# An adaLN block on one core: q, k and h1 finished in PSUM, the output bias as a matmul, modulation sums on VectorE

### Which function is being tuned?

```python
mod = (silu(c) @ wmod)                    # 512 -> 6 * 512: sa, ca, ga, sb, cb, gb
ga = sign(ga) * max(abs(ga), 0.25)        # sign(0) = 1; gb likewise
h = layernorm(x) * (1 + ca) + sa
q, k, v = split(h @ Wqkv + bqkv)
# for each chunk of tokens, with slope s per head:
scores  = (q k^T) * intra_decay           # exp(-s (i - j)), i >= j
o       = scores v + (q * exp(-s i)) S
S       = exp(-s * block) S + (k * exp(-s (block - j)))^T v
x = x + ga * (o @ Wout + bout)
h = layernorm(x) * (1 + cb) + sb
x = x + gb * ffn(h)                       # gelu(gate) * up, down
```

### What was edited?

- q, k (`qk_out`) and h1 (`modulate1`) are no longer written to SBUF by ScalarE but in place in their PSUM bank; the hi cast and the lo subtraction read them from there. A bank is free for the next tile after the lo subtraction, so `qk_tile` and `scores` wait for `qk_lo` where they waited for `qk_done`.
- The decayed q is made by VectorE from the PSUM tile, in tiles of 256 tokens; GpSimd's `decayed_q` is gone.
- The output bias is one more matmul ahead of each output projection; GpSimd's `add_bias` is gone.
- The LN1 transposes of a slot come after its projections, h1 of chunk n+3 is finished in slot n, and LN1 has two SBUF tiles where it had four. The LN2 transposes come first in a slot.
- The modulation columns are made as the gates are: a sum over the four row blocks on VectorE, and then four matmuls per piece.

```diff
@@ ScalarE
-                    ins = nc.scalar.activation(ht1[c][:, cols], B[5][:, cols], ACT.Identity,
+                    ins = nc.scalar.activation(B[5][:, cols], B[5][:, cols], ACT.Identity,
                                                bias=mcol[:, 0, 0, k:k + 1], scale=mcol[:, 0, 1, k:k + 1])
...
-                wait(act, qk_lo, v * 8 + i - 3)
-                nc.scalar.activation(qk_f[i % 4], B[i % 4][:, 0:UT], ACT.Identity, bias=bqk[:, i:i + 1],
+                tile = B[i % 4][:, 0:UT]
+                nc.scalar.activation(tile, tile, ACT.Identity, bias=bqk[:, i:i + 1],
                                      scale=1.0 / W_SCALE).then_inc(qk_done, 1)
...
+                if 4 <= n + 3 < NCH:
+                    modulate1(n + 3)
                 if n > 1:
...
                 att_hi(n)
-                if n + 4 < NCH:
-                    modulate1(n + 4)
@@ GpSimd
-                if n < NCH - 1:
-                    decayed_q(n + 1)
-                for m in ((0, 1, 2), (3, 4, 5), (6, 7))[n] if n < 3 else (n + 5,):
-                    if m < NCH:
-                        add_bias(m)
@@ VectorE
             def mod_sum(j):
 
                 dve.wait_ge(in_wmod[j % 2], 16 * (j // 2 + 1))
-                w, t = wm_in[j % 2], colsum[j // 5]
+                wait(dve, col_mm, (0, 0, 1, 2, 2, 3)[j])
+                wait(dve, mod_mm, (0, 0, 0, 0, 1, 1)[j])
+                w, t = wm_in[j % 2], colsum[j % 2]
...
             def split_qk(v, i):
...
+                tile = B[i % 4][:, 0:UT]
+                if i < KT:
+                    V.tensor_tensor(qd[v % 2][:, i, :].rearrange("p (c t) -> p c t", c=2),
+                                    tile.rearrange("p (c t) -> p c t", c=2),
+                                    qdec[:, i * C:(i + 1) * C].unsqueeze(1).to_broadcast([P, 2, C]),
+                                    ALU.mult).then_inc(qd_done, 1)
-                V.tensor_tensor(dstT[:, 1, i % KT, cols], qk_f[i % 4], dstT[:, 0, i % KT, cols],
+                V.tensor_tensor(dstT[:, 1, i % KT, cols], tile, dstT[:, 0, i % KT, cols],
                                 ALU.subtract).then_inc(qk_lo, 1)
...
             normalise1(1)
+            mod_sum(0)
+            mod_sum(1)
             wq_split(0, range(2))
             columns(0)
...
+            dve.wait_ge(exp_done, 6)
             split_qk(0, 0)
...
                 V.tensor_tensor(pr[:, :], low_banks, mask[:, :], ALU.mult).then_inc(pr_done, 1)
+                if 4 <= n + 3 < NCH:
+                    lo1(n + 3)
...
-                if n + 4 < NCH:
-                    lo1(n + 4)
-                if n == 2:
-                    mod_sum(5)
...
+                if n in (0, 1, 3):
+                    mod_sum((3, 4, 0, 5)[n])
@@ TensorE
             def mod_columns(j, ln):
 
-                pe.wait_ge(in_wmod[j % 2], 16 * (j // 2 + 1))
-                pe.wait_ge(silu_done, 1)
-                for q in range(KT):
-                    col = j % 3 * KT + q
-                    for k in range(KT):
-                        w = wm_in[j % 2][:, k, q * P:(q + 1) * P]
...
-                        ins = T_.matmul(B[(5, 7)[ln]][:, col:col + 1], w, sil[:, k:k + 1], start=(k == 0), stop=(k == KT - 1))
+                pe.wait_ge(colsum_done, j + 1)
+                for k in range(KT):
+                    w = colsum[j % 2][:, k * P:(k + 1) * P]
...
+                    ins = T_.matmul(B[(5, 7)[ln]][:, col:col + 1], w, ones[:, 0:1], start=True, stop=True)
                 ins.then_inc(col_mm, 1)
...
                 if i >= 4:
-                    pe.wait_ge(qk_done, v * 8 + i - 3)
+                    pe.wait_ge(qk_lo, v * 8 + i - 3)
...
+                T_.matmul(B[4], halves16[:, :], bias16, start=True, stop=False)
...
             def scores(n):
-                pe.wait_ge(qk_done, qk_tiles_before(n))
+                pe.wait_ge(qk_lo, qk_tiles_before(n))
...
             def state_update(n):
 
                 pe.wait_ge(kd_done, n + 1)
-                if 1 <= n + 3 < NCH:
-                    pe.wait_ge(hm_done[0], n + 2)
+                if n + 3 < NCH:
+                    pe.wait_ge(hlo_done[0], n + 2)
...
             def slot(n):
 
                 state = n < NCH - 1
+                if n > 1:
+                    if n == 2:
+                        pe.wait_ge(col_done, 2)
+                    if n == 5:
+                        pe.wait_ge(mod_row, 2)
+                    ln2(n - 2)
                 if state:
                     transpose_k(n)
                 scores(n)
-                if n == 0:
-                    mod_columns(3, 1)
-                if n > 1:
...
-                    ln2(n - 2)
...
                 read_out(n)
-                if n + 4 < NCH:
-                    pe.wait_ge(kv_done, n + 1)
-                    ln1(n + 4)
+                if n == 1:
+                    mod_columns(3, 1)
...
                 if n < NCH - 2:
                     v = n // 2 + 1
                     for i in (range(0, 6), range(6, 8))[n % 2]:
...
+                if n + 4 < NCH:
+                    pe.wait_ge(kv_done, n + 1)
+                    ln1(n + 4)
                 if n == 1:
                     mod_columns(4, 1)
```

More of the change, by code:

```diff
@@ L87, in adaln_block_kernel @@
         bga = wa[:, 17408:18432].bitcast(F32)
+        bias16 = wa[:, 16384:16384 + D]
         wb = sb("wb", [P, 2 * W_HALF], F16)
@@ L108, in adaln_block_kernel @@
         pr_rg = pr.rearrange("p (r g i) -> p r g i", r=R, g=KT)
-        qk_f = [pr[:, j * UT:(j + 1) * UT] for j in range(4)]
         gt = [pr[:, 2 * D:3 * D], pr[:, 3 * D:4 * D]]
@@ L120, in adaln_block_kernel @@
         kd = sb("kd", [P, D])
-        qd = sb("qd", [P, KT * C])
         att_hl = sb("att_hl", [P, 2, D], F16)
         ht1_all = sb("ht1", [P, GC * D])
-        ht1 = [ht1_all[:, c * D:(c + 1) * D] for c in range(GC)]
+        ht1 = [ht1_all[:, c * D:(c + 1) * D] for c in range(2)]
         wf = ht1_all[:, :]
+        qd_odd = sb("qd_odd", [P, KT * UT])
+        qd = [v.rearrange("p (g t) -> p g t", g=KT) for v in (ht1_all[:, 2 * D:4 * D], qd_odd[:, :])]
         ht2_all = sb("ht2", [P, 2 * D])
@@ L134, in adaln_block_kernel @@
         ones = sb("ones", [P, P])
+        halves16 = sb("halves16", [P, P], F16)
         dif = kd[:, 0:P].bitcast(I32)
@@ L187, in adaln_block_kernel @@
         lt_first, hm_first, hhi_first, hlo_first = (sem(n) for n in ("lt_first", "hm_first", "hhi_first", "hlo_first"))
-        mask_arg = sem("mask_arg")
+        mask_arg, bias_done = sem("mask_arg"), sem("bias_done")
         stats2_done, rstd2_done, norm2_done = (sem(n) for n in ("stats2_done", "rstd2_done", "norm2_done"))
@@ L275, in load_wmod @@
             def load_wmod(j):
-                wait(sp, *((col_mm, 0), (col_mm, 0), (col_mm, 1), (col_mm, 2), (colsum_done, 1), (col_mm, 3))[j])
+                wait(sp, colsum_done, j - 1)
                 sp.dma_start(wm_in[j % 2], wm[:, :, MODS.index(PIECES[j]), :]).then_inc(in_wmod[j % 2], 16)
@@ L382, in ln2_rstd @@
                 TT(rs, ve, epow, ALU.pow).then_inc(rstd2_done, 1)
-            def add_bias(m):
-                pool.wait_ge(norm1_done, m + 1)
-                TT(xrow(m), xrow(m), bga, ALU.add).then_inc(xb_done, 1)
             def token_sums(m):
@@ L432, in mask_cut @@
                 TT(m3, m3, ge.unsqueeze(1).to_broadcast([P, KT, C]), ALU.mult).then_inc(mask_done, 1)
[L434 to L440, removed]
             def state(n):
@@ L492, in _ @@
             ln1_rstd(4)
-            decayed_q(0)
-            pool.wait_ge(gates_done, 2)
             pool.wait_ge(sdec_done, 1)
@@ L553, in modulate1 @@
                 nc.scalar.copy(h1_hl[:, 0, :, c * C:(c + 1) * C],
-                               ht1[c].rearrange("p (k t) -> p k t", k=KT)).then_inc(hhi_done[0], 1)
+                               B[5].rearrange("p (k t) -> p k t", k=KT)).then_inc(hhi_done[0], 1)
             def modulate2(m):
@@ L600, in qk_out @@
                 act.wait_ge(qk_mm, v * 8 + i + 1)
-                wait(act, qk_lo, v * 8 + i - 3)
-                nc.scalar.activation(qk_f[i % 4], B[i % 4][:, 0:UT], ACT.Identity, bias=bqk[:, i:i + 1],
+                tile = B[i % 4][:, 0:UT]
+                nc.scalar.activation(tile, tile, ACT.Identity, bias=bqk[:, i:i + 1],
                                      scale=1.0 / W_SCALE).then_inc(qk_done, 1)
                 act.wait_ge(qk_done, v * 8 + i + 1)
-                nc.scalar.copy((qT, kT)[i // KT][:, 0, i % KT, v % 2 * UT:(v % 2 + 1) * UT], qk_f[i % 4]).then_inc(qk_hi, 1)
+                nc.scalar.copy((qT, kT)[i // KT][:, 0, i % KT, v % 2 * UT:(v % 2 + 1) * UT], tile).then_inc(qk_hi, 1)
             def pre_hi(i):
@@ L624, in _ @@
                 act.wait_ge(lt_first, k + 1)
-                h = ht1_all[:, k * D:k * D + UT]
-                nc.scalar.activation(h, B[k][:, 0:UT], ACT.Identity, bias=mcol[:, 0, 0, k:k + 1],
+                h = B[k][:, 0:UT]
+                nc.scalar.activation(h, h, ACT.Identity, bias=mcol[:, 0, 0, k:k + 1],
```

(93 more changed lines are left out.)

### What did one profiled run look like?

How to read it: one execution, slowest core, us unless ns; L and a number is a source line. 1 busy time by engine, 2 the same in 40 slices (tenths; PEclk the granted TensorE clock), 3 DMA queues, 4 the chain that set the end, 5 groups by cost and what they waited for, 6 DMA issues and landing times.

```text
span 1248.7 us, 26943 instructions
## 1 busy us (share of the span) xinstructions
PE 1205.8 (97%) x10718; PEld 884.3 (71%) x10718; DVE 945.6 (76%) x1349; ACT 593.8 (48%) x1083; POOL 414.4 (33%) x447
## 2 busy tenths in 40 slices
PE   6799989999899999999999999999999999999998
PEld 5577666566677777777777777777777777777775
DVE  4867888888688857876885788588668867885555
ACT  3544555554455444454544455354445444554433
POOL 2374477665434204411520242044105302520000
PEclk9888999999999999999999999999999999999999
DMA  9310101113111101100110011011101100100001
GB/s 330 126 35 2 36 20 46 49 48 125 60 30 40 35 1 34 43 25 18 34 34 19 21 48 34 1 35 35 35 18 34 34 17 18 44 7 1 35 34 67
DMA packets 26655, 53.24 MB, mean 43 GB/s; under 512 B 2496, under 2 KB 4544, under 8 KB 26304
## 3 DMA queue, kind: packets, MB, share of 16 engines
q1 hardware_dynamic: 26560, 51.93, 12.6%
HBM read 44.06 MB, written 7.86 MB: 42 GB/s over the span
## 4 chain that ended last, share of the span: by engine, by line
PE 84%; DVE 9%; POOL 3%; ACT 2%; issue 1%; DMA 1%; SPq 0%; POOLq 0%; ACTq 0%; DVEq 0%
PE banks L1274 46%; PE banks L1092 11%; PE banks L1093 11%; PE banks L1094 11%; PE banks L1079 2%; DVE wb L839 1%; DVE ht L812 1%; PE banks L1084 1%; DVE h L825 1%; DVE wa L819 1%; ACT hc L563 1%; PE banks L1214 1%; PE banks L1208 1%; DVE wb L868 1%; DMA h<-wmod 1%
## 5 line engine op out<-in xcount | busy, mean ns | idle before, releaser
L1274 PE MATMUL banks<-h,wa 128*128 (+1 forms) x2688 | 299.0, 273 | 3.2 <-DVE mp L1038 3.2
L1274 PE MATMUL banks<-h,wb 128*128 (+1 forms) x2688 | 298.8, 273 | 0.5 <-issue 0.5
L1274 PEld LDWEIGHTS banks<-h,wa 128*128 128x128 f16 x2688 | 262.9, 98 | 40.8 <-DVE mp L1038 3.5
L1274 PEld LDWEIGHTS banks<-h,wb 128*128 128x128 f16 x2688 | 262.7, 98 | 38.4 <-issue 1.4
L1026 DVE TENSOR_TENSOR banks<-banks,mp 128x512 f32<-128x512 f32 x64 | 44.7, 698 | 165.3 <-ACT mp L704 165.3
L1042 DVE TENSOR_TENSOR mp<-mp 128x512 f16<-128x512 f32 x128 | 152.7, 1219 | 3.6 <-ACT mp L730 0.3
L455 POOL TENSOR_TENSOR wb<-ht,wb 128x896 f16<-128x896 f32 (+1 forms) x48 | 85.0, 1792 | 137.7 <-ACT wb L619 137.7
L401 POOL TENSOR_TENSOR ht<-ht 128x256 f32<-128x256 f32 x28 | 20.3, 725 | 306.4 <-DVE ht L882 306.4
L713 ACT ACTIVATE mp<-banks 128x512 f32<-128x512 f32 x128 | 70.8, 597 | 100.7 <-DVE banks L1028 100.7
L1031 DVE SCALAR_TENSOR_TENSOR mp<-mp,banks 128x512 f32<-128x512 f32 x128 | 82.3, 684 | 46.4 <-ACT mp L713 46.4
L455 POOL TENSOR_TENSOR wa<-ht,wa 128x896 f16<-128x896 f32 (+1 forms) x40 | 69.2, 1749 | 104.0 <-ACT wa L619 104.0
(11 more groups left out here) (158 smaller groups left out, 1968.1 us busy)
## 6 DMA issues: line engine op xcount, KB each, us to landing
stage<-codes SPq DMA_DIRECT2D x48, 256.0 KB
stage<-scales SPq DMA_DIRECT2D x48, 256.0 KB
h<-wmod SPq DMA_DIRECT2D x6, 1024.0 KB, 7.4
xs<-x SPq DMA_DIRECT2D x8, 512.0 KB, 8.0
out<-xs SPq DMA_DIRECT2D x16, 256.0 KB, 2.2
wa<-w SPq DMA_DIRECT2D x1, 3584.0 KB, 13.0
h<-wqkv SPq DMA_DIRECT2D x3, 1024.0 KB, 11.0
w<-wb SPq DMA_DIRECT2D x4, 448.0 KB, 3.0
```

The lines of the kernel that those rows point to most:

```text
L1274: ins = T_.matmul(out_, w[ws], h[hs], start=start and m == 0 and th == 0 and k == 0, stop=False, skip_group_check=True)
```

### How fast was the old version?

| | us |
|---|---|
| median of 3 executions (1249.73 to 1252.79) | 1252.5 |
| the profiled execution, its own time | 1250.54 |
| its span in the profile | 1248.7 |
| TensorE busy in the span | 1205.8 (97%) |
| VectorE busy | 945.6 (76%) |
| ScalarE busy | 593.8 (48%) |
| GpSimd busy | 414.4 (33%) |
| GpSimd in the first 300 us: x plus bias (L387) | 29.1 |
| GpSimd in the first 300 us: decayed q (L439, L440) | 17.2 and 19.9 |

### What was expected?

A serial chain bounds the head to 60 us, then TensorE sets the pace at about 17 us a slot. Gains 5 + 10 + 6 less 3.4, about 17.5 us, give 1235 us, range 1224 to 1249.

### Did it help?

Run time went down by 1.7%.

The changed kernel takes 1231.38 us (median of 4 executions, 1227.49 to 1231.75) against 1252.51 us: a ratio of 0.9829 with a 95% interval of 0.9805 to 0.9853, 21.1 us less. The profiled execution took 1231.51 us, its span is 1229.7 us, 19.0 us under the span of before. First the page's busy times and clock of the changed kernel, then the same for before where they weren't shown (the clock line: tenths of full speed in 40 slices).

What follows compares the result with a forecast made beforehand.

Steps and rivals of the forecast that it cites:

- the term for the column matmuls in the slots: Slots 0 and 1: TensorE is nearly full, so its 10.7 us of column matmuls count whole, 10 us gained.
- the term for the order of the work and the relief of VectorE: Gaps before scores, up to 345 us: LN2 and LN1 transposes fill part of them, 6 us gained; VectorE loses stretched operations.
- the bias matmul: Added on TensorE: 16 times 0.215 us, a cost of 3.4 us.
- the 5.5 us wait ahead of slot 0: TensorE's gap before the scores of slot 0, claimed to mostly stay.
- The head: 0 to 60 us: sums bring columns about 7 us earlier, about 2 us go back waiting for decay exponentials, 5 us gained.
- The strongest way to the other side: Low-part split releases PSUM banks and scores: 1.5 to 2 us more waiting in 14 slots, 1258 us; slower 0.09.

Runs made afterwards that it cites:

- both reliefs undone: Changed kernel with q and k through SBUF tiles again and GpSimd again making the decayed q and adding the bias: 1237.65 us, ratio 0.9887.

### Why the forecast time was right and two of its terms were not

The prediction said 1235 us, 17.5 us gained; measured were 1231.4 us and 21.1 us. The direction and the range held, but the sum came near by luck: the term for the column matmuls in the slots was some 7 us too large, and the term for the order of the work and the relief of VectorE was too small by more than that (2.6 us with the bias matmul taken off, against 13.3 us).

**The main cause has three parts of like size.** Each was taken back alone in the changed kernel: with the column matmuls back it took 1240.6 us (9.2 us lost), with the old order of the slots (LN1's transposes ahead of the q/k projections, LN2's behind the scores) 1238.3 us (7.0 us), with q and k through SBUF and GpSimd's two jobs back together 1237.7 us (6.3 us, net of the bias matmuls and decay products that left with them). The three add up to 22.5 us, against 21.1 us gained in all; each of them carries an uncertainty of 3 to 4 us, so the near match of the sum shows little.

**The clock has a share in each part, and the prediction had no term for it.** In the kernel before TensorE stood idle for 5.5 us ahead of slot 0, and its granted clock was 0.50, the level of 1.2 GHz, from 53 to 68 us, though it was busy again from 56 us on (stretch, its length, busy us of the engines, then the granted clock):

```profile
56.00:68.00 12.00, 11.77 (x156) 10.73 (x160) 8.09 (x12) 2.69 (x5) 3.98 (x5) 0.50 0.27 83
```

From slot 0 to slot 3 the granted clock had a mean of 0.85 over 62.0 us before and of 0.97 over 54.2 us after. As an estimate from these rows, stretch times (1 - clock), the lower level took 9.3 us before and 1.6 us after, a difference as large as the 7.7 us by which that stretch got shorter; TensorE's idle time in it grew from 3.2 to 7.1 us, which about used up what the column matmuls gave back there. The prediction said that the 5.5 us wait ahead of slot 0 would mostly stay. It went. With the sums on VectorE as the only change to the kernel before it still took 5.2 us, and in every variant of the changed kernel it is gone or 1.6 us at most, so the sums did not remove it, and no run shows what did. The same stretch had a granted clock of 0.91 with the column matmuls back, 0.91 in the old order and 0.94 with both reliefs undone: by the same estimate 3.5, 3.5 and 1.8 us of the three losses are clock, and no run takes these apart.

**The head: forecast 5 us, measured about 6.** The prediction said that sums on VectorE would bring the columns about 7 us forward and that 2 us would go back to a wait for the decay exponentials. VectorE's first product of scores and mask, which marks the start of the slots, came 7.6 us earlier after the change; with the column matmuls back it came 6.2 us later again, and with the sums on VectorE as the only change to the kernel before it came 6.5 us earlier. The wait stands in VectorE's timeline after the change:

```profile
27.63 0.42 DVE L828 TENSOR_TENSOR ht<-banks,qdec 128x256 f32<-128x256 f32 x1 [2.17 <-ACT qdec L573]
```

**The columns in slots 0 and 1: forecast 10 us, measured about 2 to 3.** This step failed: "TensorE is nearly full, so its 10.7 us count whole". With the column matmuls back in the changed kernel, these slots lost 2.1 us (8.3 us at slot 3 less 6.2 us of the head); with the sums alone on the kernel before they gained 3.4 us. Both figures hold a difference in clock about as large as themselves (0.91 against 0.97, and 0.89 against 0.85, over 54 to 62 us), so what the columns alone are worth there stays open. Two reasons. The price was taken at the lower level: the group of 6.92 us had a granted clock of 0.50 and took 3.86 us at 0.99 in the changed kernel with the columns back. And being full isn't being the limit: a sum went into VectorE's queue ahead of k's decay for slot 1, for which the next output projection waits. After the change (VectorE, then TensorE's first instruction of that projection, the bias matmul):

```profile
67.51 0.47 DVE L760 TENSOR_SCALAR stage<-h,small 128x512 f32<-128x512 f32 x1
68.02 2.33 DVE L762 SCALAR_TENSOR_TENSOR stage<-h,small,stage 128x512 f32<-128x512 f32 x3
70.26 0.68 DVE L890 TENSOR_TENSOR kd<-banks,kdec 128x512 f32<-128x512 f32 x1
```
```profile
71.19 0.38 PE L1120 MATMUL banks<-wa,halves 128*128 128x512 f16 x1 [2.67 <-issue]
```

**Order and relief of VectorE: forecast 6 us less 3.4 us for the bias, measured 7.0 and 6.3 us.** The mechanism was right, its size was not. The prediction read the gaps of TensorE and thought only part of 20 us could be had. The chain of waits of before, from 170 us, shows more: a whole slot in which TensorE is only a visitor.

```profile
170.13 0.69 PE banks L1084 x4
171.20 1.16 ACT hc L563 x3
172.43 0.46 POOL hc L393
...
176.39 0.56 POOL small L382
176.98 1.37 DVE ht L812
178.35 0.60 DVE att_hl L851
178.95 1.47 DVE h L825
180.42 1.68 DVE wa L819
182.10 4.06 DVE wb L839 x2
186.24 0.49 ACT mp L602
187.65 0.69 PE banks L1084 x4
```

From LN2's transposes (L1084) through ScalarE, GpSimd and VectorE to the next LN2 transposes is a loop of 17.5 us, and the slots before had a mean of 17.56 us. The change cuts it in two ways. In order: LN2's transposes come first in the slot and no longer behind the scores, and LN1's fill the time in which the splits finish. In length: two of VectorE's operations in it no longer stretch, the split of h1 (L819, 1.68 us here, 0.68 us after) and the q/k splits (L839, 4.06 us for two here). No run put h1 alone back in SBUF, so its share stays open. LN2's normalisation and the low part of its output (L812 and L825, 1.37 and 1.47 us here) still do, with up to 2.1 and 2.2 us after. With either cut taken back the mean slot from 4 to 11 went from 16.75 us to 17.2 or 17.3 us; the slots of 15.7 us that appear after the change are near TensorE's own pace. From slot 3 to slot 11 TensorE was idle 11.7 us before and 6.5 us after, which is most of the 6 us gained there.

**Why they stretched.** Here are VectorE and GpSimd in the kernel before, in that loop:

```profile
180.34 1.76 DVE L819 TENSOR_TENSOR wa<-ht,wa 128x512 f16<-128x512 f32 x1
182.02 5.59 DVE L839 TENSOR_TENSOR wb<-mp,wb 128x256 f16<-128x256 f32 x6
```
```profile
179.43 2.12 POOL L387 TENSOR_TENSOR xs<-xs,wa 128x512 f32<-128x512 f32 x1
181.51 4.35 POOL L418 TENSOR_TENSOR h<-h,wb 128x896 f16<-128x896 f32 x2
```

Six splits, 0.42 us at their median, took 5.59 us together beside two GpSimd operations of 4.35 us together; one of the splits took 2.1 us, about as long as one of these GpSimd operations. The Trainium skill ("SBUF — State Buffer", section "SBUF: two separate sides") says that a VectorE operation with two SBUF inputs and a GpSimd operation that reads SBUF lock a shared pair of ports for the whole instruction, and that the other blocks. The runs agree: the split's mean was 415 ns with one operand in PSUM, 417 ns with GpSimd's two old jobs (the decayed q, and the bias added to x) back beside it, 440 ns with both operands in SBUF but without those jobs, and 959 ns with both undone.

**The two halves of the relief are redundant, and each has a price.** The prediction took 3.4 us for the bias matmul, in exchange for taking two jobs of 66 us, the decayed q and the bias added to x, off GpSimd. With these jobs back on GpSimd the kernel took 1227.7 us, with the tiles through SBUF 1227.0 us, neither slower than the change's 1231.4 us; the intervals of all three overlap, so that they are faster by 4 us is likely but not shown. The strongest way to the other side that the prediction named, the low-part split as the release of the bank, with 1.5 to 2 us more of waiting in each of 14 slots, is real but smaller: 7 waits of 7.2 us together.

### What carries over to other kernels?

Look for the loop in the chain of waits, not for the share of the fullest engine: where one slot's period equals the way from a set of transposes through three other engines to the next set, moving that set or shortening one link moves the whole stretch, and matmuls taken from the "full" engine give less than their duration. Before a duration is used as a price, look at the granted clock over it, and count a long idle stretch of TensorE also by what the clock did behind it. When work goes to another engine, ask what stands behind it in that engine's queue and who waits for it. Where VectorE and GpSimd stretch one another, one of two cures was enough here, an operand in PSUM or less work for GpSimd beside it; price both, and take the cheaper alone.

### What did the runs show of the hardware?

One operand in PSUM protects a VectorE subtraction from GpSimd: the 128x512 split of h1 took 1431 ns from SBUF in the kernel before and 680 ns from PSUM after, and still 680 ns with GpSimd's two jobs put back (groups by form, 57 to 300 us, in this order).

```profile
L819 DVE TENSOR_TENSOR wa<-ht,wa 128x512 f16<-128x512 f32 x12 | 17.2, 1431 | 1.8 <-ACT wa L553 1.8
```
```profile
L806 DVE TENSOR_TENSOR wa<-banks,wa 128x512 f16<-128x512 f32 x12 | 8.2, 680 | 0.0
```
```profile
L827 DVE TENSOR_TENSOR wa<-banks,wa 128x512 f16<-128x512 f32 x12 | 8.2, 680 | 0.0
```

What still reads only SBUF stretches as before. LN2's normalisation, 0.55 us at 145.07 us where GpSimd is idle, has one tensor input and took 2.10 us from 194.31 us on in the changed kernel, beside two weight subtractions of GpSimd:

```profile
194.31 2.10 DVE L799 TENSOR_SCALAR ht<-xs,small 128x512 f32<-128x512 f32 x1 [0.71 <-POOL small L384]
```
```profile
194.24 3.91 POOL L415 TENSOR_TENSOR h<-h,wb 128x896 f16<-128x896 f32 x2
```

Also not expected: a group of 32 one-column matmuls took 6.99 us at 8 us into the kernel and 3.79 us in slot 1, though the profile gives a granted clock of 1.00 for the first 40 us. The duration there is that of the same group at a granted clock of 0.50 (6.92 us, at 58 us), and the granted clock doesn't show it. Why is open.
